# Attention with routed experts: score banks, order within an iteration, pads and list of tiles changed

## The edit

First scores go to banks 0, 1 and 7 in turn (`s1_banks`), and the side results to banks 5 and 6 alone. The order of the work in an iteration is written out anew for TensorE, ScalarE, VectorE and GpSimd. Rows to pad are worked out from the counts after 14 of the 16 batches, with 768 rows padded for each expert instead of 256, and the scatter of batch 14 waits for the pads. The list of tiles is worked out without shared results in between, and the shared results use two banks in turn.

```diff
+COUNTED = 14
...
+PADS = (B - COUNTED) * S + TT
...
-        ps_s1 = [ps[:, q, :].rearrange("p (a t) -> p a t", a=2) for q in range(QT)]
+        s1_banks = [0, 1, 7] * 5 + [1]
+        ps_s1 = [ps[:, bank, :].rearrange("p (a t) -> p a t", a=2) for bank in s1_banks]
         ps_st = [ps[:, 2 + a, :] for a in range(2)]
         ps_pv = ps[:, 4, :]
-        MISC = dict(OTT0=0, OTT1=0, ONT=0, QK=0, RT=1, V=1, T=1, WO=1, X2T=1, MT1=2, VAR=2, POS=2, MT0=2, CNT=2)
+        MISC = dict(RT=1, MT1=1, MT0=0, V=1, OTT1=0, OTT0=0, VAR=0, T=0, ONT=1, POS=1, QK=0, WO=1, X2T=1, CNT=1)
...
+        def s1_free(n):
+            return max((m for m in range(n) if s1_banks[m] == s1_banks[n]),
+                       default=max(m for m in range(len(s1_banks)) if s1_banks[m] == s1_banks[n]) - len(s1_banks)) + 1
...
+                    if isinstance(b, int) and b == COUNTED:
+                        pool.wait_ge(s["pads_out"], 16 * NE)
...
+                        rows_of_tokens(i - 3, 1 - par)
+                        keep_columns(i - 3)
                     if has(i, -3):
...
                     if has(i, 4):
                         scatter(i - 4, par)
-                    if has(i, 3):
-                        keep_columns(i - 3)
...
+                def first(i, par, u, q):
+                    if not has(i, 0):
+                        return
+                    g, j = u // 2, 2 * (u % 2)
+                    if u % 4 == 0 and q == 0:
+                        pe.wait_ge(s_ld[u // 4], LOADS * (i + 1))
+                    wait(pe, s["max_r"], QT * UNITS * i + s1_free(QT * u + q))
+                    nc.tensor.matmul(ps_s1[QT * u + q][:, :, :], qa[par][:, g, q * P:(q + 1) * P], ka[par][:, g, j:j + 2, :],
+                                     start=True, stop=True).then_inc(s["s1_ps"], 1)
...
-                        prev[:] = ("on_r", 2 * (i - 2) + 1), ("x2nT_r", i - 3), ("mt_r", 2 * (i - 1) + 1)
-                    for u in range(UNITS):
-                        if has(i, 0):
-                            g = u // 2
-                            if u % 4 == 0:
-                                pe.wait_ge(s_ld[u // 4], LOADS * (i + 1))
-                            j = 2 * (u % 2)
-                            for q in range(QT):
-                                wait(pe, s["max_r"], QT * (UNITS * i + u - 1) + q + 1)
-                                nc.tensor.matmul(ps_s1[q][:, :, :], qa[par][:, g, q * P:(q + 1) * P], ka[par][:, g, j:j + 2, :],
-                                                 start=True, stop=True).then_inc(s["s1_ps"], 1)
-                        if has(i, 1):
-                            b, bp = i - 1, 1 - par
-                            if u % 4 == 0:
-                                pe.wait_ge(s_mrow[u // 4], MROWS * (b + 1))
-                            for a in range(2):
-                                h = 2 * u + a
-                                g, j = h // HG, h % HG
-                                wait(pe, s["exp_r"], H * b + h - 1)
-                                for q in range(QT):
-                                    last = nc.tensor.matmul(ps_st[a][:, q * S:(q + 1) * S], ka[bp][:, g, j, q * P:(q + 1) * P], qa[bp][:, g, :], start=True, stop=True)
-                                last.then_inc(s["st_ps"], 1)
-                        before_values(i, par, u)
-                        b, g, lag = pv_at(i, u)
-                        if g is not None and has(i, lag):
-                            values(b, g, (par + lag) % 2)
-                        after_values(i, par, u)
-                        for n in shared_here(i, u):
-                            shared(n)
...
+                    first(i, par, 0, 0)
+                    if has(i, 4):
+                        rows_in(i - 4, par)
+                    second(i, par, 0, 0)
+                    second(i, par, 0, 1)
+                    first(i, par, 0, 1)
+                    values(i, par, 0)
+                    if has(i, 1):
+                        maxima(i - 1, 1)
+                    first(i, par, 1, 0)
+                    second(i, par, 1, 0)
+                    first(i, par, 1, 1)
+                    second(i, par, 1, 1)
+                    if has(i, 4):
+                        gates(i - 4)
+                    if has(i, -1):
+                        variances(i + 1)
+                    first(i, par, 2, 0)
+                    first(i, par, 2, 1)
+                    second(i, par, 2, 0)
+                    second(i, par, 2, 1)
+                    if has(i, 0):
+                        values_in(i, par)
+                    if has(i, 2):
+                        heads_out(i - 2, 1)
+                    values(i, par, 2)
+                    first(i, par, 3, 0)
+                    second(i, par, 3, 0)
+                    first(i, par, 3, 1)
+                    second(i, par, 3, 1)
+                    if has(i, 2):
+                        heads_in(i - 2)
+                    if has(i, -2):
+                        tokens_in(i + 2)
+                    first(i, par, 4, 0)
+                    first(i, par, 4, 1)
+                    second(i, par, 4, 0)
+                    second(i, par, 4, 1)
+                    values(i, par, 4)
+                    if has(i, 0):
+                        maxima(i, 0)
+                    first(i, par, 5, 0)
+                    second(i, par, 5, 0)
+                    first(i, par, 5, 1)
+                    second(i, par, 5, 1)
+                    if has(i, -2):
+                        projections(i + 2, par)
+                    first(i, par, 6, 0)
+                    if has(i, 4):
+                        ranks(i - 4)
+                    second(i, par, 6, 0)
+                    first(i, par, 6, 1)
+                    second(i, par, 6, 1)
+                    values(i, par, 6)
+                    first(i, par, 7, 0)
+                    if has(i, 2):
+                        heads_mixed(i - 2)
+                    second(i, par, 7, 0)
+                    second(i, par, 7, 1)
+                    first(i, par, 7, 1)
+                    if has(i, 1):
+                        heads_out(i - 1, 0)
...
+                def counts(n):
+                    pe.wait_ge(s["tsum_r"], n + 1)
+                    nc.tensor.matmul(misc("CNT", "cnt_r", 1 + n // B)[:, 0:NE], ones_b[:, :], taken_sum[:, :], start=True, stop=True).then_inc(s["cnt_ps"], 1)
+                run(pe, iteration, {0: biases, COUNTED + 4: lambda: counts(COUNTED)})
+                counts(B)
...
+                def iteration(i, par):
+                    row_maximum(i, 0, 0)
+                    if has(i, 2):
+                        normalised(i - 2, 0)
+                    row_maximum(i, 0, 1)
+                    if has(i, 3):
+                        guess(i - 3)
+                    for n in shared_here(i, 0):
+                        shared(n)
+                    row_maximum(i, 1, 0)
                     if has(i, 4):
+                        logits_read(i - 4)
+                    row_maximum(i, 1, 1)
+                    if has(i, 4):
+                        largest(i - 4)
                     if has(i, -1):
+                        variances_low(i + 1)
+                    if has(i, 4):
+                        their_experts(i - 4)
+                    for n in shared_here(i, 1):
+                        shared(n)
+                    row_maximum(i, 2, 0)
...
+                shared, (rows_to_pad, *tile_list), (shared_parts, shared_out), routed = experts_programs["vector"](dve)
...
+                run(dve, iteration, {0: rest_of_1, COUNTED + 4: rows_to_pad})
                 n = len(shared_at)
+                for k in range(n + 2, NS):
+                    dve.wait_ge(s["xkeep"], k + 1)
+                    shared_parts(k, k % XT)
                 for steps in tile_list:
                     steps()
-                    shared(n)
-                    n += 1
-                for n in range(n, NS):
-                    shared(n)
+                for k in range(n, NS):
+                    dve.wait_ge(s["x2keep"], k - 1)
+                    shared_out(k - 2, k % 2)
                 routed()
...
+    def pads(sp):
+        sp.wait_ge(s["pad_i_r"], 1)
+        for e in range(NE):
+            row = sp.value_load(padi[0:1, e:e + 1], min_val=0, max_val=XROWS - PADS)
+            sp.dma_start(xrows[bass.ds(row, PADS), :].rearrange("(n p) w -> p n w", p=P), pad_row[:, 0:1, :].to_broadcast([P, PADS // P, XW])).then_inc(pads_out, 16)
...
-        sp.wait_ge(s["pad_i_r"], 1)
-        for e in range(NE):
-            row = sp.value_load(padi[0:1, e:e + 1], min_val=0, max_val=DUMMY - TT)
-            sp.dma_start(xrows[bass.ds(row, TT), :].rearrange("(q p) w -> p q w", p=P), pad_row[:, :, :]).then_inc(pads_out, 16)
         sp.wait_ge(list_r, 1)
-        sp.wait_ge(pads_out, 16 * NE)
...
-        def down(n, m, w, y=0, free=0):
+        def down(n, m, w):
             pe.wait_ge(s["h_r"], n + 1)
-            wait(pe, s["y_r"], n - free)
```

(223 more changed lines are left out.)

502 lines of the change are left out of this document (205 added, 297 removed).

## What the kernel has to compute

```python
# x: (16, 256, 128), h = layernorm(x)
q, k, v = (heads(h @ W.T) for W in (Wq, Wk, Wv))         # 16 heads, d = 8
q_c, k_c = q - mean(q), k - mean(k)
cov = q_c @ k_c.T / d
var = sum(q_c**2)/(d-1) * sum(k_c**2).T/(d-1) / d
x = x + (softmax(cov + var) @ v) @ Wo.T
t = layernorm(x)                                         # 4096 tokens
probs = softmax(t @ Wg); vals, idx = top_k(probs, 2)
w = vals / (sum(vals) + 1e-9)
routed = sum_k w[k] * (silu(t @ W1[idx[k]] + b1) @ W2[idx[k]] + b2)
shared = silu(t @ Ws1 + bs1) @ Ws2 + bs2
out = x + routed + 0.1 * shared
```

## Baseline

| | |
|---|---|
| time, median of 3 runs | 565.14 us (564.85 to 567.26) |
| profiled execution | 565.61 us, span 563.8 us |
| mean granted TensorE clock | 0.959 of full |
| TensorE busy | 469.2 us, 83% |
| VectorE busy | 388.8 us, 69% |
| ScalarE busy | 322.1 us, 57% |
| GpSimd busy | 274.4 us, 49% |
| chain that ended last | TensorE 53%, VectorE 22%, issue 10%, DMA 5%, SyncE's queue 5%, ScalarE 4% |

### One profiled run, no edit

How to read it: one execution, slowest core, us unless ns; L and a number is a source line. 1 busy time by engine, 2 the same in 40 slices (tenths; PEclk the granted TensorE clock), 3 DMA queues, 4 the chain that set the end, 5 groups by cost and what they waited for, 6 DMA issues and landing times.

```text
span 563.8 us, 14436 instructions
## 1 busy us (share of the span) xinstructions
PE 469.2 (83%) x4140; PEld 351.0 (62%) x4178; DVE 388.8 (69%) x1186; ACT 322.1 (57%) x743; POOL 274.4 (49%) x542
## 2 busy tenths in 40 slices
PE   3679887888888898898889979888699999999900
PEld 2235454555555555565555548887599999999900
DVE  5577776888888888888788853656465556556337
ACT  2227776777777777777777855443244544454524
POOL 4533224674546454655464564352036566666630
PEclk9988999999999999999999999998799999999965
DMA  7323443243122312231232000002312322232147
GB/s 219 98 59 101 134 118 82 76 125 90 50 59 72 88 44 60 73 84 46 56 107 62 22 21 10 11 21 77 94 30 75 83 68 75 75 81 74 37 162 284
DMA packets 61409, 45.13 MB, mean 80 GB/s; under 512 B 9011, under 2 KB 56923, under 8 KB 61356
## 3 DMA queue, kind: packets, MB, share of 16 engines
q1 hardware_dynamic: 56812, 36.06, 23.0%
q0 software_dynamic: 4544, 8.44, 4.9%
HBM read 25.24 MB, written 19.87 MB: 80 GB/s over the span
## 4 chain that ended last, share of the span: by engine, by line
PE 53%; DVE 22%; issue 10%; DMA 5%; SPq 5%; ACT 4%; DVEq 1%; POOL 0%; POOLq 0%; another core or an unknown queue 0%; ACTq 0%
PE ps L1112 16%; DVE negmax L967 9%; PE ps L722 6%; PE ps L626 6%; PE ps L733 5%; PE ps L1101 4%; PE ps L1102 4%; PE ps L1103 4%; DMA ka<-dk 2%; ACT probs L547 2%; PE ps L1091 2%; DMA xrows<-pad_row 1%; PE ps L676 1%; PE ps L677 1%; DVE ve L835 1%
## 5 line engine op out<-in xcount | busy, mean ns | idle before, releaser
L967 DVE TENSOR_REDUCE negmax<-ps 128x2 f32<-128x512 f32 x256 | 171.4, 682 | 43.1 <-PE ps L722 32.9
L547 ACT ACTIVATE probs<-ps 128x512 f32<-128x512 f32 x256 | 138.9, 595 | 65.7 <-PE ps L733 62.7
L722 PE MATMUL ps<-ka,qa 128*128 128x512 bf16 x218 | 77.0, 397 | 32.7 <-DVE negmax L967 23.3
L446 POOL DMA_INDIRECT xrows<-xrow,slot x64 | 63.7, 995 | 75.3 <-issue 75.3
L733 PE MATMUL ps<-qa,ka 128*128 128x256 bf16 x512 | 78.2, 274 | 1.2 <-ACT probs L547 0.9
L626 PE MATMUL ps<-probs,vx 128*32 128x256 f32 x1024 | 68.5, 385 | 0.2 <-ACT probs L547 0.2
L733 PEld LDWEIGHTS ps<-qa,ka 128*128 128x128 bf16 x512 | 49.0, 98 | 27.7 <-ACT probs L547 3.0
L1332 POOL DMA_INDIRECT orows<-vx,probs x40 | 41.7, 1042 | 47.8 <-DVE vx L1270 37.8
L722 PEld LDWEIGHTS ps<-ka,qa 128*128 128x128 bf16 x256 | 21.9, 98 | 60.6 <-DVE negmax L967 44.4
L1332 POOL DMA_INDIRECT orows<-vx,ka x38 | 40.2, 1057 | 21.4 <-DVE vx L1270 14.0
L626 PEld LDWEIGHTS ps<-probs,vx 128*32 128x32 f32 x1024 | 26.7, 109 | 22.1 <-issue 10.5
(11 more groups left out here) (206 smaller groups left out, 1141.0 us busy)
## 6 DMA issues: line engine op xcount, KB each, us to landing
qa<-dq SPq DMA_DIRECT2D x32, 128.0 KB
ka<-dk SPq DMA_DIRECT2D x128, 32.0 KB
probs<-xrows SPq DMA_DIRECT2D x20, 129.0 KB, 2.2
ka<-xrows SPq DMA_DIRECT2D x19, 129.0 KB, 2.3
dq<-qk_parts SPq DMA_DIRECT2D x16, 128.0 KB
dk<-qk_parts SPq DMA_DIRECT2D x16, 128.0 KB
w1f<-L_ffn_W SPq DMA_DIRECT2D x8, 256.0 KB, 3.2
records<-L_ffn_W SPq DMA_DIRECT2D x8, 256.0 KB, 3.7
```

The lines of the kernel that those rows point to most:

```text
L446: nc.gpsimd.indirect_dma_start(out=xrows, out_offset=bass.IndirectOffsetOnAxis(ap=slot[par][:, n:n + 1], axis=0), in_=xrow[par][:, q, k, : ...
L547: nc.scalar.activation(probs[g % 2][:, 2 * (u % 2) + a, :, :].rearrange("p q t -> p (q t)"), ps_st[a], ACT.Exp).then_inc(s["exp_r"], 1)
L722: nc.tensor.matmul(ps_s1[q][:, :, :], qa[par][:, g, q * P:(q + 1) * P], ka[par][:, g, j:j + 2, :], start=True, stop=True).then_inc(s["s1_p ...
L967: nc.vector.tensor_reduce(negmax[:, q, 2 * u:2 * u + 2], ps_s1[q], AX.X, ALU.max, negate=True).then_inc(s["max_r"], 1)
```

## Timing with the edit

Run time went down by 4.8%.

The changed kernel takes 538.44 us (median of 4 runs, 536.6 to 540.0) against 565.1 us before: a ratio of 0.9519, 95% interval 0.9473 to 0.9565, or 26.7 us less. The profiled execution has a span of 535.1 us against 563.8, which is 28.7 us less. TensorE's busy time is nearly the same (469.5 us against 469.2), so the gain is in the main idle time that went. The split of busy and idle is rough: the trace before has 4140 records of matmuls to 4178 of weight loads, and of the 256 matmuls of first scores it has 218, so it shows TensorE somewhat less busy than it was.

What follows compares the result with a forecast made beforehand. The prediction took TensorE and VectorE waiting on each other in the attention loop, and the seam to the routed experts, to bound the kernel. 565 - 18 (loop) - 5.5 (seam) = 541.5, said as 542 us, 8 in 10 between 530 and 557.

Steps and rivals of the forecast that it cites:

- The waits between TensorE and VectorE bound the loop: Attention loop: no engine full, both wait through two banks of first scores; VectorE idles 14.9 us in 114, 2.5 a batch.
- What a batch would save: Attention loop: a batch falls from about 19.2 to 17.9 us, 1.3 us saved, 18 us over some 14 full batches.
- the floor of 16.9 us for TensorE: Attention loop: TensorE's own work in a batch, 35.2/40 x 19.2 us, below which a batch could not go.
- The allowance of 1 us above the floor: Attention loop: idle time kept by dependent small steps and only two side banks, so 17.9 us a batch over 16.9.
- the strongest way to a slower kernel: Attention loop: TensorE waits for readers of two side banks, a batch takes 19.9 us, kernel 570 us; slower given 0.06.
- Its other half: Attention loop: GpSimd's column copy ahead of its scatters adds to TensorE's waits, part of the 19.9 us batch; slower given 0.06.
- The seam: Before the routed experts: pads moved away and list in one go let TensorE go on without its gap, 5 to 6 us saved.
- The pads have nearly free DMA time: Last two batches: pads three times as large fit there, as the DMA share is near nothing; no cost counted.
- the sum of the forecast: Whole kernel: 565 us less 18 in the attention loop and 5.5 at the seam gives 541.5, said as 542 us.

## Looking back

### Why the prediction was right in its direction and range, and where its steps missed

The forecast was 542 us (530 to 557); the kernel takes 538.44 us. The main cause of the gain is the third bank of first scores together with orders that let two banks carry all side results. The changed kernel with its first scores in two banks took 559.39 us (18.3 us a batch), with three it takes 538.44 us (16.5 us a batch): 21 of the 26.7 us. The third bank put into the old orders, in the one way that was tried, made the kernel slower: 572.14 us against 566.41 for the kernel before, run beside it (ratio 1.0107), at 19.5 us a batch.

**The waits between TensorE and VectorE bound the loop: right.** VectorE's idle time ahead of its maxima fell from 14.9 us in 100 maxima to 3.2 us in 90, and TensorE went from 35.2 to 39.8 us busy in 40.

**What a batch would save was mis-sized.** The forecast was 1.3 us a batch, down to 17.9 us, and 18 us in all. A batch saved 2.4 us (18.9 to 16.5), and the last maxima end 30.5 us earlier (321.1 to 290.7). Two readings failed. The 19.2 us of a batch before came from one interval of a step whose intervals run from 18.7 to 19.3 us; seven in a row give 18.9. And the floor of 16.9 us for TensorE was that interval times its busy share before. A share of 70.17 in 80 us times 18.9 is 16.6 us, and the changed kernel runs a batch in 16.5 us. Such a share is good to some per cent only: the changed kernel and the one with its pads put back behind the last batch have the same loop at 16.5 us a batch, and their traces show TensorE busy 79.45 and 77.81 us of 80, the second with fewer matmul records. The allowance of 1 us above the floor, for dependent steps and only two side banks, was not needed: in 80 us of the loop (200 to 280) TensorE is busy 79.45 us. The new orders avoid nearly all waits of TensorE in the loop: 0.4 us of it are left in 200 to 290 us, against 6.2 us for the maxima and 3.5 us for the variances before.

**What was named as the strongest way to a slower kernel was a real mechanism.** It said that with two banks for side results TensorE waits for their readers and a batch takes 19.9 us, 570 us in all. In the old orders that happened: 19.5 us and 572.14 us, with 3.7 us of a new wait of the maxima's transposes for the reading of the logits in 90 us. The new orders avoid it. Its other half, GpSimd's copy of the columns ahead of its scatters, cost nothing in the loop (16.5 us a batch with the copy on either side) and shows in the last iterations alone. The Trainium skill, "PSUM — Partial Sum Buffer", in "PSUM bank collisions raise a hardware error", has the rule that a bank is to be guarded by a semaphore between TensorE and a reader; the waits in the kernel are of that kind, and these runs show what one costs where bank and order do not fit.

**The seam: right in size, not in its limit.** Forecast were 5 to 6 us saved, measured 5.2 (16.9 to 11.7 us from the counts to the second routed tile). The list was ready 6.6 us after the counts (368.67 - 362.07; forecast 5.4). But the first fetch waited on: it went out at 370.18 us, after the scatter of the last batch, whose last piece GpSimd issues at 366.90. That scatter is late since the scatter of batch 14 waited for the pads until 354.99. With the pads behind the last batch and the list still in one go, the seam took 17.7 us, no less than the 16.9 us before: the list alone did not shorten it.

**The pads have nearly free DMA time: wrong.** They were said to cost nothing in the last two batches' time. The eight pads, issued from 332.0 us, hold up the scatter of batch 13 (9.02 us from issue to landing of its last piece, where 2.38 us are seen for one of batch 14 once the pads have landed, in the kernel with GpSimd's copy of the columns put back behind its scatter) and that of batch 14 (until 354.99). TensorE then waits 3.85 us for a row copy (the last batch's rows, which GpSimd writes and TensorE transposes), and its granted clock is 0.80 in the 10 us around that, between its levels of 1.2 and 2.4 GHz:

```profile
340.00:350.00 10.00, 6.14 (x48) 5.18 (x47) 3.84 (x14) 3.52 (x9) 4.22 (x16) 0.80 1.25 174
```

With the pads put back behind the last batch, the stretch from the last maxima to the counts took 67.7 us instead of 71.4, the seam 17.7 instead of 11.7, and the kernel 541.28 us. TensorE still waited 3.25 us for the row copy, so that wait is mostly not the pads'. What they did was to end it 3.8 us later, counted from the last maxima (56.5 us against 52.7). By the two timelines about 2.2 us of that (an estimate) are the late landing, for which GpSimd waits 2.42 us, and about 1.6 us the extra count after 14 batches: TensorE waits 1.42 us until VectorE has read it from the bank they share, and GpSimd's scatter starts that much later. All in all the early pads are worth 1 to 3 us (2.8 by the medians, 1.0 by the ratios to the kernel before run beside each), which is not clear of the noise, and not the whole seam.

**The last iterations were left out of the sum.** They took 71.4 us against 63.2 for the same matmuls (507 and 508 records), a loss of 8.2 us: 4.8 us more busy time of TensorE, at a mean granted clock of 0.90 against 0.97, and 3.3 us more idle time. By cause, 3.7 us go with the early pads, as above, and 4.5 remain without them. In these iterations TensorE does the shared expert's tiles, and GpSimd's copy of the columns, now ahead of the scatter, waits 13.15 us for the transposed rows before it starts at 331.58. With that copy behind the scatter again (pads still early) the stretch took 64.3 us at a clock of 0.97, so the copy's place explains most of the loss, and the two parts, 7.1 us and 3.7 us, overlap. But the kernel's time of 536.72 us can't be told from 538.44, as in both the pads set when the last scatters run: batch 14's starts at 355.54 us there and at 354.99 in the changed kernel. Copy last and pads late together were not tried, so how the 8.2 us split between the two causes is not settled further.

That the sum of the forecast, -18 - 5.5, came near the measured -26.7 is in part luck: a loop gain put 12 us too small stood against 8 us of loss that it did not have.

### What to carry to other kernels

When two engines hand banks to each other, a further bank may pay only once the order of the side work is rewritten for the banks that are left, as here: count for each step who last read its bank, and place it after that reader. Work pulled forward into a stretch with idle DMA time still delays small transfers that others wait for there, and a wait of the next writer on it can set the end of the stage. Take the period of a loop from several repeats, and TensorE's busy share as a rough guide to its floor, to be checked against how many matmul records the trace has.

### What was not expected of the hardware

Eight pads of 387 KB, issued in 13.3 us, lengthened a small scatter's way: its last piece took 9.02 us from issue to landing, where 2.38 us are seen for a piece issued after the pads had landed. After TensorE's wait of 3.85 us at 343.3 us its matmuls of 256 columns run at 0.21 us each where they take 0.11 us otherwise, and the product that takes 1.79 us takes 3.00 us: the granted clock gives part of the wait's price a second time. The wait of 3.25 us in the kernel with late pads shows the same, with a clock of 0.66 from 340 to 350 us.
